# Sums and side matmuls issued as one burst, three bursts in eight attention steps

## The diff under test

Side parts stand at steps 1, 4 and 6 of eight (counted from 0), with 2, 4 and 2 of the eight matmuls, and the sums at steps 1 and 6, ahead of the side matmuls. A step with side work has no values; others have up to two, or three with more than three tiles waiting; a step with sums alone has one. Each 128x128 side matmul of the keys, queries, output projection and experts becomes four on 128x32 tiles while attention runs; the value projection, the transposes and the gate stay as they are.

```diff
@@ -24,8 +24,10 @@
-BURSTS = (2, 4, 7)
-CUTS = (0, 3, 6, NCH)
+BURSTS = (1, 4, 6)
+CUTS = (0, 2, 6, NCH)
+SUM_STEPS = (1, 6)
+QUARTERS = True
 NORM_STEP = 25
 ROOT_STEPS = (22, 25)
...
@@ -118,7 +120,7 @@
     slot, r = ls // 8, ls % 8
-    places = (3, 4, 7) if slot == 3 and norm_of(u) else BURSTS
+    places = (3, 4, 6) if slot == 3 and norm_of(u) else BURSTS
     return (slot, places.index(r)) if u < NU and r in places else (None, None)
...
@@ -169,15 +171,20 @@
         u, ls = i // US, i % US
         busy = part_of(u, ls)[0]
         due, group = [], None
-        if not busy and g < NTL // GROUP and i >= GROUP * g + GROUP + 1:
+        if g < NTL // GROUP and i >= GROUP * g + GROUP + 1 and (ls % 8 in SUM_STEPS or i >= NTL):
             group = g
             g += 1
-        elif not busy:
-            while k < NTL and k <= i - 2 and len(due) < 3:
-                if k % NT == 0 and k > 0 and i < k + 6:
-                    break
-                due.append(k)
-                k += 1
+        if busy:
+            most = 0
+        elif group is not None and i < NTL:
+            most = 1
+        else:
+            most = 3 if i - 1 - k > 3 else 2
+        while k < NTL and k <= i - 2 and len(due) < most:
+            if k % NT == 0 and k > 0 and i < k + 6:
+                break
+            due.append(k)
+            k += 1
         values.append(due)
         sums.append(group)
     return values, sums
...
@@ -630,12 +637,23 @@
+        def multiply(bank, w, at, rhs, start, stop, quarters):
+
+            if not quarters:
+                return te.matmul(bank[:, :], w[:, at:at + 128], rhs, start=start, stop=stop,
+                                 skip_group_check=True)
+            for j in range(4):
+                mm = te.matmul(bank[32 * j:32 * j + 32, :], w[:, at + 32 * j:at + 32 * j + 32], rhs,
+                               start=start, stop=stop, tile_position=(0, 32 * j),
+                               skip_group_check=True)
+            return mm
...
@@ -653,9 +671,9 @@
-                    mm = te.matmul(bank[:, :], w[:, cc * 256 + e * 128:cc * 256 + e * 128 + 128],
-                                   hT[:, cc * S + c * 512:cc * S + c * 512 + 512],
-                                   start=(cc == 0), stop=(cc == NCH - 1), skip_group_check=True)
+                    mm = multiply(bank, w, cc * 256 + e * 128,
+                                  hT[:, cc * S + c * 512:cc * S + c * 512 + 512],
+                                  cc == 0, cc == NCH - 1, quarters)
             if hi == NCH:
...
@@ -790,30 +808,30 @@
-        def expert(label, lo, hi):
+        def expert(label, lo, hi, quarters):
...
-                mm = te.matmul(bank[:, :], h2T[t][:, cc * 128:cc * 128 + 128],
-                               wT[e][:, cc * D + h * 512:cc * D + h * 512 + 512],
-                               start=(cc == 0), stop=(cc == NCH - 1), skip_group_check=True)
+                mm = multiply(bank, h2T[t], cc * 128,
+                              wT[e][:, cc * D + h * 512:cc * D + h * 512 + 512],
+                              cc == 0, cc == NCH - 1, quarters)
...
@@ -827,7 +845,7 @@
-                side(label, lo, hi)
+                side(label, lo, hi, QUARTERS)
...
@@ -868,7 +886,7 @@
-            side(label, 0, NCH)
+            side(label, 0, NCH, False)
```

More of the change, by code:

```diff
@@ L636, in open_use, with project @@
             return bank_of(label)
-        def project(label, lo, hi):
+        def project(label, lo, hi, quarters=False):
             kind, q = label[0], label[1]
@@ L753, in sum_tiles, with out_proj @@
             mm.then_inc(s_zb, 1)
-        def out_proj(label, lo, hi):
+        def out_proj(label, lo, hi, quarters):
             _, c, t, h = label
@@ L761, in out_proj @@
             for cc in range(lo, hi):
-                mm = te.matmul(bank[:, :], attT[:, cc * 512 + t * 128:cc * 512 + t * 128 + 128],
-                               wo[:, cc * D + h * 512:cc * D + h * 512 + 512],
-                               start=(cc == 0), stop=(cc == NCH - 1), skip_group_check=True)
+                mm = multiply(bank, attT, cc * 512 + t * 128,
+                              wo[:, cc * D + h * 512:cc * D + h * 512 + 512],
+                              cc == 0, cc == NCH - 1, quarters)
             if hi == NCH:
@@ L798, in expert, with side @@
             for cc in range(lo, hi):
-                mm = te.matmul(bank[:, :], h2T[t][:, cc * 128:cc * 128 + 128],
-                               wT[e][:, cc * D + h * 512:cc * D + h * 512 + 512],
-                               start=(cc == 0), stop=(cc == NCH - 1), skip_group_check=True)
+                mm = multiply(bank, h2T[t], cc * 128,
+                              wT[e][:, cc * D + h * 512:cc * D + h * 512 + 512],
+                              cc == 0, cc == NCH - 1, quarters)
             if hi == NCH:
                 mm.then_inc(s_pu, 1)
-        def side(label, lo, hi):
+        def side(label, lo, hi, quarters):
             kind = label[0]
             if kind in "kqv":
-                project(label, lo, hi)
+                project(label, lo, hi, quarters)
             elif kind == "wo":
-                out_proj(label, lo, hi)
+                out_proj(label, lo, hi, quarters)
             elif kind == "t":
@@ L815, in side @@
             else:
-                expert(label, lo, hi)
+                expert(label, lo, hi, quarters)
         for i in range(NTL + US):
```

## What the kernel has to compute

```python
q = rope((x_n @ Wq).reshape(b, s, 32, 32)) ; k = rope((x_n @ Wk).reshape(b, s, 32, 32))
v = (x_n @ Wv).reshape(b, s, 16, 64)                # x_n: layer norm of x
probs = softmax(q @ k^T / sqrt(32))                 # per half head
w = probs[:, :, 0] - lam * probs[:, :, 1]           # lam from four small vectors
attn = rmsnorm(w @ v) * (1 - LAMBDA_INIT)
x = x + attn @ Wo
e0 = silu(x_n @ w0.T + b0) ; e1 = silu(x_n @ w1.T + b1)   # x_n: layer norm of the new x
out = x + e0 * fw[:, 0:1] * m0 + e1 * fw[:, 1:2] * m1     # top two of eight gate weights
```

## Where the time went without the edit

| what | before |
|---|---|
| time, median of 3 | 2215.53 us (2214.91 to 2216.09) |
| profiled execution, span | 2214.8 us |
| ScalarE busy | 2063.1 us, 93% |
| TensorE matmul busy | 2010.2 us, 91% |
| the exponential (L1355), 2048 of them | 1917.8 us, mean of one 1034 ns |
| scores (L716), 8192 matmuls | 838.6 us; 139.6 us idle ahead of them, 108.8 us of it ended by L1355 |

### Its profile

One profiled execution on the slowest core, in us unless ns is written; L12 is line 12 of the kernel. 1 busy time (PEld: TensorE's weight loads), 2 busy tenths in 40 slices (PEclk: granted clock), 3 DMA queues, 4 the chain that ended last, 5 costly groups with the idle time before them and its releaser, 6 DMA issues.

```text
span 2214.8 us, 64647 instructions; the slowest of 8 cores (2207.5 to 2214.8 us)
## 1 busy us (share of the span) xinstructions
PE 2010.2 (91%) x23728; PEld 815.8 (37%) x23728; DVE 881.6 (40%) x1857; ACT 2063.1 (93%) x2342; POOL 446.8 (20%) x505
## 2 busy tenths in 40 slices
PE   4859999999999999999878889989899898998977
PEld 2433334433334433344333333433234332342334
DVE  6752454334443244443222224333443323433345
ACT  5549999999999999999999999999999999999964
POOL 5853443124441134421100000000000000000000
PEclk9889999999999999999999999999999999999998
DMA  9551122021212111222651131102311113111021
GB/s 254 168 116 32 44 40 47 23 52 40 51 33 48 29 41 33 63 61 64 116 114 35 42 101 45 43 15 63 120 44 33 44 33 120 45 45 44 4 94 39
DMA packets 59665, 137.46 MB, mean 62 GB/s; under 512 B 13084, under 2 KB 34040, under 8 KB 53416
## 3 DMA queue, kind: packets, MB, share of 16 engines
q1 hardware_dynamic: 32424, 88.29, 15.4%
q0 software_dynamic: 26944, 45.04, 8.5%
HBM read 112.41 MB, written 33.46 MB: 66 GB/s over the span
## 4 chain that ended last, share of the span: by engine, by line
ACT 50%; PE 31%; issue 10%; DVE 4%; POOL 3%; DMA 2%; ACTq 1%; SPq 0%; DVEq 0%; POOLq 0%
ACT pt L1355 48%; PE psS L716 10%; PE psX L732 6%; PE psZ L749 4%; PE psP L656 3%; PE psP L762 2%; PE psP L799 1%; PE psP L787 1%; PE psP L648 1%; DMA xb<-x 1%; ACT zb L1334 1%; PE pn L799 1%; POOL Est L1436 1%; POOL Ost L1437 1%; DMA K_s<-Ost 0%
## 5 line engine op out<-in xcount | busy, mean ns | idle before, releaser
L1355 ACT ACTIVATE pt<-psS 128x1024 bf16<-128x1024 f32 x2048 | 1917.8, 1034 | 31.2 <-PE psS L716 25.9
L716 PE MATMUL psS<-Qb,Kb 64*64 64x512 bf16 x8192 | 838.6, 396 | 139.6 <-ACT pt L1355 108.8
L732 PE MATMUL psX<-pt,Vb 64*64 64x512 bf16 x4096 | 599.6, 378 | 0.2 <-ACT pt L1355 0.2
L732 PE MATMUL psY<-pt,Vb 64*64 64x512 bf16 x4096 | 593.2, 379 | 1.1 <-issue 1.1
L716 PEld LDWEIGHTS psS<-Qb,Kb 64*64 64x64 bf16 x8192 | 267.3, 103 | 843.6 <-issue 824.1
L749 PE MATMUL psZ<-pt,ones_s 128*32 128x512 bf16 x4096 | 317.4, 387 | 0.5 <-ACT pt L1355 0.5
L732 PEld LDWEIGHTS psX<-pt,Vb 64*64 64x64 bf16 x4096 | 245.4, 106 | 93.5 <-issue 10.7
L732 PEld LDWEIGHTS psY<-pt,Vb 64*64 64x64 bf16 x4096 | 223.0, 106 | 1.5 <-issue 1.5
L1485 POOL DMA_DIRECT2D attn_s<-anbuf x31 | 17.3, 559 | 756.9 <-DVE anbuf L1082 691.9
L656 PE MATMUL psP<-hT,wk_s 128*128 128x512 bf16 x432 | 125.4, 399 | 1.3 <-DVE vst L938 1.3
L1436 POOL TENSOR_TENSOR Est<-tec,tos 128x512 bf16<-128x512 f32 x47 | 61.6, 1311 | 314.2 <-DVE toc L929 313.1
(11 more groups left out here) (207 smaller groups left out, 1712.7 us busy)
## 6 DMA issues: line engine op xcount, KB each, us to landing
Kb<-K_s SPq DMA_DIRECT2D x188, 128.0 KB, 4.1
Vb<-V_s SPq DMA_DIRECT2D x23, 1024.0 KB, 5.2
xb<-x SPq DMA_DIRECT2D x32, 512.0 KB, 5.8
V_s<-vst POOLq DMA_DIRECT2D x64, 128.0 KB, 2.5
x<-x SPq DMA_DIRECT2D x16, 512.0 KB, 7.3
out<-zb POOLq DMA_DIRECT2D x12, 512.0 KB, 10.5
K_s<-Est POOLq DMA_DIRECT2D x32, 128.0 KB, 2.2
K_s<-Ost POOLq DMA_DIRECT2D x32, 128.0 KB, 2.2
```

The source lines that it names most:

```text
L716: mm = te.matmul(psS[kh * 64:kh * 64 + 64, p * 1024 + hd * 512:p * 1024 + hd * 512 + 512], Kb[ks % 3][r:r + 64, k0:k0 + 64], Qb[u % 3][m][ ...
L732: mm = te.matmul(bank[hd * 64:hd * 64 + 64, :], Vb[vs % 2][r:r + 64, j * 128 + hd * 64:j * 128 + hd * 64 + 64], pt[r:r + 64, p0 + hd * 512 ...
L1355: sc.activation(pt[:, r * 1024:r * 1024 + 1024], psS[:, p * 1024:p * 1024 + 1024], AF.Exp, scale=SCALE).then_inc(s_se, 1)
```

## Measured

Change in run time: +5.8%.

The changed kernel takes 2347.36 us against 2215.81 us: 1.0578 times the time before (95% interval 1.0549 to 1.0607), 131.6 us slower. The direction was forecast; the time lies 7 us above the upper bound of 2340 us. Some executions ran with a lower clock on one die and are left out of all ratios, so each run is given as a ratio to the kernel before, taken beside it.

What follows compares the result with a forecast made beforehand. Bound: ScalarE's exponentials and TensorE's scores, tied by two scores buffers. To the 2215.81 us before, 0.45 us over 120 and 72 slots would add 86 us, gates a little; somewhat less was taken: 2296 us, between 2235 and 2340.

Steps and rivals of the forecast that it cites:

- TensorE saves half a microsecond in eight steps and can't use it: In eight steps, two of five tile-shape switches go, saving TensorE about half a microsecond, which turns into waiting.
- Three gaps of 1.31 to 1.33 us, 0.2 us lost at each: Between scores: joined sums and side matmuls, or four side matmuls, exceed 1.12 us by about 0.2 us, three times.
- 0.45 us a slot, 54 us for 120 slots of projections: In the projections' 120 slots, too long gaps between scores cost 0.45 us each.
- The bursts behind output projection and experts add 32 us, gates a little: In 72 slots of output projection and experts, 0.45 us each; gates joined with sums add a little.
- Steps without side work lose nothing: Steps outside the 120 projection and 72 output projection and expert slots: the forecast gave them no loss.
- Less than the full sum, as the slack is roughly known: Whole kernel: less than the full 86 us taken, as the slack is small and roughly known; 2296 us predicted.
- The other side: a slack near 0.4 us hides the bursts, 2198 us: Whole kernel: bursts stay hidden, ScalarE runs at 0.924 us throughout, end about 2198 us; chance of faster 0.12.
- The column tiles: Side matmuls split onto 128x32 tiles: the forecast had no cost term for the split.

## Review

### Why the prediction was right in its cause and too low in its size

The main cause of the 131.6 us is the length of the gap between two scores. With two score buffers a score can come about 1.12 us after the one before without holding ScalarE up: its period of 0.92 us and 0.2 us of slack. Gaps of 1.10 us fit: in the kernel before, this run of exponentials, (19.56 - 1.03) / 20 = 0.93 us each, goes unbroken over several of them in the value projection.

```profile
699.29 19.56 ACT L1355 ACTIVATE pt<-psS 128x1024 bf16<-128x1024 f32 x21
```

The new order makes gaps of 1.30 to 1.42 us three times in eight steps, and each delays ScalarE, by about 0.1 to 0.27 us in the eight steps looked at. With every second matmul of the bursts left out, in the same order, the kernel came from 1.058 to 1.013 times the old time; the same halving in the old order gave 0.989, so it is not the lighter work alone: of the 131 us between the orders 77 go with the length of the bursts and 54 stay.

Point by point, where a step is one score tile with its exponential, a slot eight steps, and the tail units 19 to 31 with output projection, gates and experts:

- *TensorE saves half a microsecond in eight steps and can't use it.* Right. Scores waited 262.1 us for exponentials instead of 108.8 us, and TensorE's busy share fell from 91% to 85% while the kernel got slower.
- *Three gaps of 1.31 to 1.33 us, 0.2 us lost at each.* Right for keys and queries: gaps of 1.31, 1.30 and 1.32 us, 0.27, about 0.1 and 0.26 us lost, and eight steps of 7.98 us, where 0.6 us over 7.39 was forecast. Too low for the value projection: it keeps 128x128 tiles, and coming from the 128x32 tiles of the sums it starts 0.10 us later, so its gap is 1.42 us.
- *0.45 us a slot, 54 us for 120 slots of projections.* Measured 63 us, 0.52 us a slot. In units 5 to 14 the distance between exponentials grew from 0.942 to 1.001 us in key and query slots, 0.47 us in eight steps, and from 0.943 to 1.027 us in value slots, 0.67 us. So the term was right for keys and queries (0.6 less the 0.1 that the old order lost make 0.5, a little over the 0.45 used) and undersized for values, by twice the 0.10 us above.
- *The bursts behind output projection and experts add 32 us, gates a little.* This term and the next are where the forecast failed. The tail lost 56 us. At the 0.47 us of key and query slots, which have the same tiles, its 72 slots make 34 us; some 20 us are other, and most of them are what was put at "a little". Before, a gate burst stood alone, 24 times, with gaps of 1.30 to 1.33 us. Now 18 of the 24 stand behind sums, and 16 of these gaps last 1.85 to 1.88 us. Scores, sums, gate and exponential in the changed kernel, at a granted clock of 1.00:

```profile
1458.03 0.41 PE L734 MATMUL psS<-Qb,Kb 64*64 64x512 bf16 x4
1458.37 0.62 PE L767 MATMUL psZ<-pt,ones_s 128*32 128x512 bf16 x8
1458.92 1.06 PE L805 MATMUL psP<-gwf,h2f 128*128 128x8 f32 x8
...
1459.90 0.41 PE L734 MATMUL psS<-Qb,Kb 64*64 64x512 bf16 x4
...
1460.43 2.85 ACT L1373 ACTIVATE pt<-psS 128x1024 bf16<-128x1024 f32 x3 [0.71 <-PE psS L734]
```

  ScalarE idles 0.71 us, where it idled 0.20 us behind a gate burst alone at 1396.86 in the kernel before. Transposes for the gate (L793) met the sums too: in 15 of 24 the gap is 1.44 to 1.60 us, where it was mostly 0.92. An estimate from these gaps is 18 times 0.54 us (1.87 less 1.33) and, counted over 1.12 us, 15 times 0.35 us, together some 15 us. In one of the 18 the clock had fallen to 1.2 GHz as well:

```profile
1483.35 1.14 PE L734 MATMUL psS<-Qb,Kb 64*64 64x512 bf16 x8
...
1484.42 1.05 PE L767 MATMUL psZ<-pt,ones_s 128*32 128x512 bf16 x8
...
1485.40 1.88 PE L805 MATMUL psP<-gwf,h2f 128*128 128x8 f32 x8
...
1487.21 0.64 PE L734 MATMUL psS<-Qb,Kb 64*64 64x512 bf16 x4
...
1487.96 1.02 ACT L1373 ACTIVATE pt<-psS 128x1024 bf16<-128x1024 f32 x1 [2.15 <-PE psS L734]
```

```profile
1486.00:1488.00 2.00, 2.00 (x14) 1.55 (x18) 0.48 (x3) 0.04 (x1) 0.00 (x0) 0.50 0.00 0
```

  There sums and gate hold ScalarE up for 2.15 us. No run moved gates and transposes alone, so the split of the 20 us stays an estimate.
- *Steps without side work lose nothing.* The forecast counted only slots with side work. Units 15 to 18, which have none, lost 9 us: steps at the start of a half unit now hold little TensorE work, and behind them the granted clock was 0.50 when sums and values caught up. With the old rule for sums and values in just these steps, 220 us of this stretch held 238 exponentials instead of 228, as many as before the change, with the granted clock 0.99 instead of 0.96, and the median was 2335.55 us instead of 2347.36 us.
- *Less than the full sum, as the slack is roughly known.* Wrong way: the full sum of 86 us was itself too low, and 80 us was taken; the time came 7 us above the upper bound of 2340 us.
- *The other side: a slack near 0.4 us hides the bursts, 2198 us.* It did not come. The slack lies near the 0.2 us worked out: gaps of 1.10 us fitted and gaps of 1.30 us did not, where a slack of 0.4 us would have hidden both.
- *The column tiles* were not given a cost, rightly: in the old order the kernel took 1.0008 times the time (0.9988 to 1.0028), and in the new order whole tiles were slower, 1.069 against 1.058.

### What to carry to other kernels

In a loop of two engines over two buffers, the distance between two tiles of the producer may exceed the consumer's period only by a slack: two periods less both latencies and both handovers. Here that is 1.85 - 1.03 - 0.41 - 0.22, about 0.2 us over the period of 0.92 us. Work this out from the rows before moving anything, since the mean load of the engine doesn't show it. Fewer and longer bursts save switches, but only a burst that fits the slack is free. When two kinds of work may share a gap, price every pair that can meet: the longest gaps here were not those of the regular slots, but sums with a gate burst, 1.87 us. When work is spread by a fixed calendar of steps, look also at the steps where there is little of it, and at what the clock does there.

### What was not expected of the hardware

Four matmuls on 128x32 tiles in place of one on 128x128 cost nothing measurable (1.0008 times the time, 0.9988 to 1.0028, with 1152 of them split), and behind sums on 128x32 tiles they start after 0.44 us, where 128x128 tiles start after 0.54 us. A stretch with TensorE busy 0.92 of 2 us was followed by a granted clock of 0.50, in units that had held 1.00 throughout before, and the price came behind it: 0.96 and 0.30 us of ScalarE idle at the next catching up.
